# Attention's products as column tiles of 32, and the experts' inner weights loaded during the choice

**Profile.** How to read it: one execution, slowest core, us unless ns; L and a number is a source line. 1 busy time by engine, 2 the same in 40 slices (tenths; PEclk the granted TensorE clock), 3 DMA queues, 4 the chain that set the end, 5 groups by cost and what they waited for, 6 DMA issues and landing times. The chain is left out here.

```text
span 4576.9 us, 118852 instructions
## 1 busy us (share of the span) xinstructions
PE 3981.2 (87%) x49552; PEld 2526.1 (55%) x49552; DVE 3057.2 (67%) x5402; ACT 2329.0 (51%) x3872; POOL 2370.9 (52%) x1536
## 2 busy tenths in 40 slices
PE   4499788999999997479979799699999999997799
PEld 2366454333333334246647444487788778886577
DVE  6411255888888875731146476699999899997575
ACT  2122143677777772022235477667777776763233
POOL 1154444222222224024423255499999999998454
PEclk7799898999999998689989999899999999998899
DMA  7333367565666546233332376533333333342662
GB/s 211 115 52 52 82 230 213 82 94 94 94 93 95 95 80 218 76 110 53 50 70 83 137 279 246 189 90 97 102 99 87 102 101 96 96 100 88 248 225 79
DMA packets 339597, 549.36 MB, mean 120 GB/s; under 512 B 55489, under 2 KB 239201, under 8 KB 339041
## 3 DMA queue, kind: packets, MB, share of 16 engines
q1 hardware_dynamic: 285552, 467.46, 38.6%
q0 software_dynamic: 24576, 34.10, 4.6%
q10 hardware_dynamic: 28912, 40.02, 2.4%
HBM read 335.69 MB, written 212.32 MB: 120 GB/s over the span
## 5 line engine op out<-in xcount | busy, mean ns | idle before, releaser
L2542 POOL TENSOR_TENSOR s_hc<-s_hs,s_ct 128x1024 f32<-128x1024 f32 x512 | 1214.7, 2386 | 64.6 <-DVE s_hs L2521 49.6
L2521 DVE TENSOR_TENSOR_SCAN s_hs<-s_dA,s_psB 128x1024 f32<-128x1024 f32 x512 | 1168.5, 2286 | 98.9 <-PE s_psB L2445 26.2
L2445 PE MATMUL s_psB<-s_diag,s_duT 128*32 128x128 f32 x32768 | 966.0, 274 | 72.6 <-DVE s_hs L2521 45.0
L2445 PEld LDWEIGHTS s_psB<-s_diag,s_duT 128*32 128x32 f32 x32768 | 913.6, 110 | 174.2 <-issue 90.3
L1392 DVE CUSTOM_DVE_ANT_0 a_masked<-a_psM,k_later 128x1024 f32<-128x1024 f32 (+7 forms) x1024 | 724.7, 750 | 145.8 <-PE a_psM L1450 143.1
L1374 ACT ACTIVATE a_wt<-a_psE 128x512 f32<-128x512 f32 (+1 forms) x1216 | 625.0, 579 | 268.6 <-PE a_psE L1476 259.1
L2386 ACT ACTIVATE s_dA<-s_dlt,s_aneg 128x1024 f32<-128x1024 f32 x512 | 587.8, 1148 | 340.8 <-DVE s_hs L2521 334.5
L1353 POOL TENSOR_SCALAR_AFFINE_SELECT a_wt<-a_wt 128x512 f32<-128x512 f32 x256 | 162.3, 634 | 693.3 <-ACT a_wt L1374 693.3
L2366 ACT ACTIVATE s_diag<-s_ident,s_bt 128x128 f32<-128x128 f32 x956 | 317.6, 388 | 13.4 <-ACT s_ys L2375 13.4
L1450 PE MATMUL a_psM<-a_kst,a_qst 96*128 96x512 bf16 (+3 forms) x1152 | 306.1, 330 | 14.8 <-DVE a_mx L1392 10.8
L1476 PE MATMUL a_psE<-a_qst,a_kst 99*128 99x512 bf16 (+3 forms) x1152 | 308.7, 329 | 6.7 <-ACT a_wt L1374 6.4
(11 more groups left out here) (368 smaller groups left out, 6193.6 us busy)
## 6 DMA issues: line engine op xcount, KB each, us to landing
s_dlt<-dd SPq DMA_DIRECT2D x128, 512.0 KB
a_qst<-qs SPq DMA_DIRECT2D x144, 128.0 KB
a_kst<-ks SPq DMA_DIRECT2D x144, 128.0 KB
yd<-s_ys ACTq DMA_DIRECT2D x33, 512.0 KB
vs<-a_va ACTq DMA_DIRECT2D x32, 512.0 KB, 3.6
zsd<-s_zs SPq DMA_DIRECT2D x32, 512.0 KB, 2.7
ucd<-s_uc SPq DMA_DIRECT2D x8, 2048.0 KB, 10.3
dd<-s_dl SPq DMA_DIRECT2D x32, 512.0 KB, 3.6
```

The lines of the kernel that those rows point to most:

```text
L2445: ins = pe.matmul(psB[s][DG * m:DG * (m + 1), c * P:(c + 1) * P], duT[j % 2][:, c, DG * r:DG * (r + 1)], diag[:, place(NB * g + m, u), c, ...
L2521: dve.tensor_tensor_scan(hs[k % 2][:, :], dA[k % 2][:, :], psB[s][:, :], 0.0, ALU.mult, ALU.add).then_inc(scanned, 1)
L2542: pool.tensor_tensor(hc[NB * (g % 2) + r][:, :], hs[k % 2][:, :], ct[:, g, :], ALU.mult).then_inc(weighed, 1)
```

**Old kernel.**

| what | before |
|---|---|
| time, median of 3 | 4580.02 us |
| profiled execution, its time / its span | 4578.64 / 4576.9 us |
| TensorE products, busy | 3981.2 us (87%) |
| VectorE, busy | 3057.2 us (67%) |
| ScalarE, busy | 2329.0 us (51%) |
| GpSimd, busy | 2370.9 us (52%) |
| attention, 1200 to 1400 us: TensorE / VectorE / ScalarE busy | 192.08 / 170.09 / 142.51 us of 200 |
| attention, 1200 to 1400 us: granted TensorE clock, DMA share | 1.00, 0.61 |
| experts' stage, 240 to 360 us: TensorE busy, granted clock | 120.00 of 120 us, 1.00 |

**Reference program.**

```python
def attention(x, w_qkv, w_out, b_out):
    q, k, v = split(einsum('btd,de->bte', x, w_qkv))       # 16 heads, Hd = 16
    logits = einsum('bhqd,bhkd->bhqk', q, k) * Hd ** -0.5
    attn = softmax(logits + (1 - tril) * -1e10)
    return einsum('bhqk,bhkd->bhqd', attn, v) @ w_out + b_out

def experts(x, Wr, br, W_up, b_up, W_down, b_down):
    S = softmax(x @ Wr + br)
    G, idx = top_k(S.T, n_tok // 8)                         # per expert
    mid = silu(einsum('keh,ehf->kef', x[idx], W_up[group]) + b_up[group])
    out = einsum('kef,efh->keh', mid, W_down) + b_down      # f = 682
    return zeros.at[idx].add(G[..., None] * out)
```

**Patch.** Three things change. In attention, every product psM and psE, and the one that turns the maxima (`parts`), is made as four (three) products of 32 output partitions each instead of one of 128 (96), as those of psO are. The inner weights and biases of all experts are loaded by the choice stage, after its own transfers; the experts' stage gathers its first rows ahead of its fills and starts the loads of the outer weights when these rows have landed; it uses the identity that is already in place. In `down` the four 43-row products stand together at the head, and the 128-row products run bank by bank.

```diff
@@ attention, TensorE
+QC = AUG                      # 32
-                        ins = pe.matmul(psM[:, place[u] + c:place[u] + c + r], qst[g % HG][0:SK, x, j * P:(j + 1) * P],
-                                        kst[g % HG][0:SK, x, c:c + r], start=True, stop=True)
+                        for m in range(0, P, QC):
+                            ins = pe.matmul(psM[m:m + QC, place[u] + c:place[u] + c + r],
+                                            qst[g % HG][0:SK, x, j * P + m:j * P + m + QC],
+                                            kst[g % HG][0:SK, x, c:c + r], start=True, stop=True)
...
-                        ins = pe.matmul(psE[s % NE][:, x * (q1 - q0):(x + 1) * (q1 - q0)],
-                                        kst[g % HG][0:SK + PARTS, x0 + x, kt * P:(kt + 1) * P],
-                                        qst[g % HG][0:SK + PARTS, x0 + x, q0:q1], start=True, stop=True)
+                        for m in range(0, P, QC):
+                            ins = pe.matmul(psE[s % NE][m:m + QC, x * (q1 - q0):(x + 1) * (q1 - q0)],
+                                            kst[g % HG][0:SK + PARTS, x0 + x, kt * P + m:kt * P + m + QC],
+                                            qst[g % HG][0:SK + PARTS, x0 + x, q0:q1], start=True, stop=True)
@@ moe_choose, SyncE
+                sp.wait_ge(v_loaded, 64)
+                for dst, src in inner:
+                    sp.dma_start(dst, src).then_inc(inner_loaded, 16)
...
+                sp.wait_ge(inner_loaded, 16 * len(inner))
@@ moe_ffn, SyncE
-                sp.dma_start(ident[:, :], consts["ident"]).then_inc(ident_loaded, 16)
-                sp.dma_start(bu[:, :, :].rearrange("p g f -> p (g f)"), bup).then_inc(bu_loaded, 16)
-                sp.dma_start(bu_hi[HI:HI + FR, :], bup[0:FR, :]).then_inc(bu_loaded, 16)
+                sp.wait_ge(g_loaded[0], 16 * HT)
                 for e in range(E):
-                    if e % GS == 0:
-                        sp.dma_start(wup[:, e // GS, :, :],
-                                     Wup.rearrange("g (h p) f -> g p h f", p=P)[e // GS]).then_inc(wup_loaded[e // GS], 16)
@@ moe_ffn, GpSimd
-                for u in range(2):
-                    pool.memset(mid[u][:, FT - 1, :], 1.0).then_inc(ones_ready, 1)
...
-                for n in range(AHEAD):
+                gather(0)
+                for u in range(2):
+                    pool.memset(mid[u][:, FT - 1, :], 1.0).then_inc(ones_ready, 1)
+                for n in range(1, AHEAD):
                     gather(n)
@@ moe_ffn, TensorE, down(n)
                     for j in range(2):
-
                         for k in range(2):
                             lo, c = HI * k, slice(j * P, (j + 1) * P)
                             wd = wdn_hi[lo:lo + FR + 1, e, :] if k else wdn[0:FR + 1, e, FT - 1, :]
-                            pe.matmul(outer(n)[k][:, j * D:(j + 1) * D], mid[u][lo:lo + FR + 1, FT - 1, c], wd, start=True, stop=False)
-                        for k in range(2):
+                            pe.matmul(outer(n)[k][:, j * D:(j + 1) * D], mid[u][lo:lo + FR + 1, FT - 1, c], wd,
+                                      start=(j == 0), stop=False)
+                    for k in range(2):
+                        for j in range(2):
                             t = 2 * k + j
                             for f in range(FT - 1):
                                 ins = pe.matmul(outer(n)[k][:, j * D:(j + 1) * D], mid[u][:, f, t * P:(t + 1) * P],
-                                                wdn[:, e, f, :], start=False, stop=(f == FT - 2))
-                            if j == 1:
-                                ins.then_inc(down_ready, 1)
+                                                wdn[:, e, f, :], start=False, stop=(j == 1 and f == FT - 2))
+                        ins.then_inc(down_ready, 1)
```

More of the change, by code:

```diff
@@ L33 @@
 ROW = D + E
+HI = 64
 def hold(eng, sem, value, passed):
@@ L144, in moe @@
         fixed = {n: a.sb(n, shape, dt) for n, shape, dt in fixed}
+        wup, bu, bu_hi = a.sb("wup", [P, NG, DH, F]), a.sb("bu", [P, NG, FT]), a.sb("bu_hi", [P, NG * FT])
+        inner = [(wup[:, g, :, :], Wup.rearrange("g (h p) f -> g p h f", p=P)[g]) for g in range(NG)]
+        inner += [(bu[:, :, :].rearrange("p g f -> p (g f)"), bup), (bu_hi[HI:HI + FR, :], bup[0:FR, :])]
         moe_router(nc, tag + "r", x_in, x_out, xn_dram, Wr, br, consts, logit, fixed, front)
-        moe_choose(nc, tag + "c", xn_dram, logit, slots, None if front else (x_out, x_in), **fixed)
-        moe_ffn(nc, tag + "f", x_out, xn_dram, Wup, bup, Wdown, bdown, consts, slots)
+        moe_choose(nc, tag + "c", xn_dram, logit, slots, None if front else (x_out, x_in), inner, **fixed)
+        moe_ffn(nc, tag + "f", x_out, xn_dram, wup, bu, bu_hi, Wdown, bdown, fixed["ident"], slots)
 def moe_router(nc, tag, x_in, x_out, xn_dram, Wr, br, consts, logit, fixed, front):
@@ L432, in _, with moe_choose @@
                 logits(B - 1)
-def moe_choose(nc, tag, xn_dram, logit, slots, passing, ident, same16, below16, pcol, trow):
+def moe_choose(nc, tag, xn_dram, logit, slots, passing, inner, ident, same16, below16, pcol, trow):
     with ExitStack() as ctx:
@@ L483, in moe_choose @@
         lo_ready = a.sem("lo_ready")
-        d_step, passed_on = a.sem("d_step"), a.sem("passed_on")
+        d_step, passed_on, inner_loaded = a.sem("d_step"), a.sem("passed_on"), a.sem("inner_loaded")
         STEPS = 30
@@ L499, in _ @@
                              Srow[:, :, :]).then_inc(s_stored, 16)
+                sp.wait_ge(v_loaded, 64)
+                for dst, src in inner:
+                    sp.dma_start(dst, src).then_inc(inner_loaded, 16)
                 if passing:
-                    sp.wait_ge(v_loaded, 64)
                     for b in range(B):
@@ L643, in _, with moe_ffn @@
                 link.wait()
-def moe_ffn(nc, tag, x_out, xn_dram, Wup, bup, Wdown, bdown, consts, slots):
-    HI = 64
+def moe_ffn(nc, tag, x_out, xn_dram, wup, bu, bu_hi, Wdown, bdown, ident, slots):
     HALF, HT = 512, 4
@@ L659, in moe_ffn @@
         a = Pool_(nc, ctx, tag)
-        ident = a.sb("ident", [P, P])
-        wup = a.sb("wup", [P, NG, DH, F])
-        bu = a.sb("bu", [P, NG, FT])
         wdn = a.sb("wdn", [P, E, FT, D])
         wdn_hi = a.sb("wdn_hi", [P, E, D])
-        bu_hi = a.sb("bu_hi", [P, NG * FT])
         g = [a.sb(f"g{u}", [P, HT, ROW]) for u in range(AHEAD)]
@@ L673, in moe_ffn @@
         psD = [a.ps(f"psD{k}", [P, BANK]) for k in range(2)]
-        ident_loaded, bu_loaded, ones_ready = a.sem("ident_loaded"), a.sem("bu_loaded"), a.sem("ones_ready")
-        wup_loaded, wdn_loaded = a.sems("wup_loaded", NG), a.sems("wdn_loaded", E)
+        ones_ready, wdn_loaded = a.sem("ones_ready"), a.sems("wdn_loaded", E)
         g_loaded = a.sems("g_loaded", AHEAD)
@@ L754, in _ @@
                 act.wait_ge(ones_ready, 2)
-                act.wait_ge(bu_loaded, 32)
                 def inner(n, f):
@@ L821, in up @@
                     pe.wait_ge(gT_ready, DH * n + DH)
-                    pe.wait_ge(wup_loaded[grp], 16)
                     for f in range(FT):
@@ L853, in down @@
                                 ins = pe.matmul(outer(n)[k][:, j * D:(j + 1) * D], mid[u][:, f, t * P:(t + 1) * P],
-                                                wdn[:, e, f, :], start=False, stop=(f == FT - 2))
-                            if j == 1:
-                                ins.then_inc(down_ready, 1)
-                pe.wait_ge(ident_loaded, 16)
+                                                wdn[:, e, f, :], start=False, stop=(j == 1 and f == FT - 2))
+                        ins.then_inc(down_ready, 1)
                 turn(0)
@@ L1458, in parts @@
                     pe.wait_ge(m_used, free[u])
-                    pe.matmul(psM[0:PARTS * GH * LT, place[u]:place[u] + P], mp[:, :, :].rearrange("p k n -> p (k n)"),
-                              identb[:, :], start=True, stop=True).then_inc(m_ready, 1)
+                    for m in range(0, PARTS * GH * LT, QC):
+                        ins = pe.matmul(psM[m:m + QC, place[u]:place[u] + P],
+                                        mp[:, :, :].rearrange("p k n -> p (k n)")[:, m:m + QC],
+                                        identb[:, :], start=True, stop=True)
+                    ins.then_inc(m_ready, 1)
                 def maxima(s):
```

**After the run.** New time over old: 0.992, so faster.

The changed kernel takes 4545.9 us (median of 4 runs, 4543.34 to 4548.57) against 4580.86 us of the kernel before on the same chip: 0.992 of it, 95% interval 0.9905 to 0.9934, or 35 us less. Forecast were 65 us less, with a range that holds the measured time.

A forecast was written before the change was run, and what follows sets the result against it. The prediction took attention as bound by TensorE, with VectorE close behind. From 4580 us it took 50 for attention and 14 for the experts, giving 4516 us; predicted 4515 us, range 4455 to 4568.

The forecast's parts named there:

- the term of attention: Attention, all products in one shape: net gain between 38 and 77 us, taken as 50 us.
- The turns between shapes of product: Attention, around psO's 32-column products: 0.2 us lost per block, 384 blocks, 77 us expected to go.
- The price of more instructions: Attention's narrower sets: extra weight load and product pairs at 29.5 ns each give back at worst 39 us.
- the experts' part: Both experts' stages: earlier first transposes 4 us, twice, and 43-row products standing together 6 us; 14 us less in all.
- The rival, that VectorE takes the gain: Attention: VectorE's own handshakes leave part of the 38 to 77 us unused, so 50 us; no chance of its own given.
- The new order of the outer products: Experts' outer products: 43-row products together save two turns in each of 32 blocks, 0.2 us a pair, 6 us.
- The earlier start of the stage: Experts' stage, first transposes: waits for gathered rows sharing queues with weights, and the fill ahead, go away; 4 us, twice.
- The strongest way to a slower kernel: Attention: four bf16 streams not side by side, or issue above 29.5 ns a pair; adds 154 us, 4643 us; slower 0.09.

**Why the prediction was right in its range and too high in its gain.**

Forecast were 4515 us from 4580, in a range of 4455 to 4568; measured were 4545.9 against 4580.9. The direction and the range held. The gain of 35 us is 54% of the 65 forecast, and it is made up differently: the term of attention was too high and that of the experts too low. The range held because it was wide; the narrower bounds that the forecast gave for attention alone, 38 to 77 us, did not.

**The turns between shapes of product: right, in attention.** The forecast took 0.2 us from each of 384 blocks of the float32 products that stand between 128-column bf16 products, as they started 0.31 us after the product ahead (others 0.21) and the next one started 0.07 us before their end (others 0.17). After the change both gaps are those of neighbours of one shape, 0.22 and 0.17 us. With the loads of queries, keys and values left out of both kernels, so that all but one of the stops are gone, TensorE was busy 834 us in attention in place of 904: 70 us less, where 77 were forecast. The Trainium skill, "TensorEngine Tiling (Array Packing)", section "Key Properties", says that a change of tiling mode drains the engine; the trace agrees, with 0.1 us on either side.

**The price of more instructions: the right worry at the wrong place.** The forecast charged up to 39 us for sets of narrow products, at 29.5 ns a pair of weight load and product. Those 29.5 ns were taken from float32 products of 128 columns, and they are near the pace at which such products stream: attention's own float32 products of 512 columns follow each other in 0.86 us for eight, which is 27 ns for each 128 columns. The new bf16 sets of 128 columns run at 14 ns a pair, no slower than before, and the term is nothing. The price that was paid is in the supply of instructions, and the forecast had no term for it. This is the step that failed: "Attention's net is between 38 and 77 us ... 50 us", where attention took 15.5 us less in the profiled executions (954.6 to 939.1) and, with its tiles changed alone, the kernel 20 us less.

**The main cause of the small gain in attention** is that TensorE ran out of instructions. It uses them up 2.5 times as fast (15,460 pairs in 942 us, 6,180 in 958 before), and they come in packets of 16.4 KB over the same DMA engines as the data. Every 28 us the loads of a later group hold these engines near full for some 14 us; ahead of one stop no packet of TensorE's instructions set out for 13 us. TensorE ran dry 11 times, for 19.1 us together, each time at the same place of the count of its instructions modulo 256, which is one packet, and went on 1.3 to 2.0 us after a packet had landed. Behind six of the stops the granted clock was 0.50 (1.2 GHz) for 3.4 to 10.2 us.

With these loads left out the changed kernel took 4514.7 us, with one stop, and the kernel before 4583.4: 69 us apart, and 35 with the loads. The burst costs the changed kernel 31 us and the kernel before nothing (1.0004, 0.9995 to 1.0014). In the traces of attention these are 30 us: 18 of stops, 18 of products that took longer at the low clock, less some 6 by which other waits grew without the loads. Of the 69 us the experts' part is 20, so attention is worth 49 when its instructions arrive (43 by its stretch in the traces, 951.9 to 909.2 us), near the 50 of the forecast.

**The rival, that VectorE takes the gain,** was a part of the forecast (50 of up to 77 us), and that part was right. TensorE's idle time put down to VectorE's maxima grew from 28.9 us to 48.7 with the loads left out, so 20 of the 70 us that its products saved went there. It does not explain the 31 us that were lost beyond that: without the loads VectorE got through 5% more instructions in the same 600 us.

**The experts' part: too low, 14 against 20 us.** The new order of the outer products alone saved 12.8 us (ratio 0.997, 0.996 to 0.998) where 6 were forecast: the pair of turns there costs 0.40 us in a half of an expert, not 0.2. The four 43-row products together take 1.06 us to the next, where two pairs took 0.63 each, and the large products behind them 8.74 us in one block where they took 8.93 in two. The price was carried over from attention's products, 32 columns wide and all rows deep, to products of 43 rows, and covered only one of the two places. The earlier start of the stage gave 4.2 us in the second layer and 6.0 in the first, 4 each forecast. In the second layer the first gathered rows took 2.8 us at the median to land, in place of 6.2; they and the weights are on two DMA queues (q0 and q1), so what they share are the engines and not, as the forecast had it, the queue. The experts' part alone saved 20 us in all (0.9956, 0.994 to 0.9973), a little less than these terms together.

**The strongest way to a slower kernel,** four bf16 streams that don't run side by side, did not come about: four products of 512 columns and 32 output partitions take 0.22 us, as one of 128 did.

**What to carry to other kernels.**

Cutting a product into tiles buys overlap with instructions. Compare not only the issue rate with the streaming time, but the rate at which TensorE's instruction stream is used (here 16.4 KB every 8 us, one packet) with how long bulk loads may hold the DMA engines (here 14 us): idle time put down to issue, in the middle of a set of products, at the end of a burst, with the clock at half behind it, is how it shows. A pair of turns between shapes costs TensorE 0.2 to 0.4 us here; gathering products of one shape saves it without one more instruction, and the 12.8 us of that reordering were the surest part of this change.

**What was not expected of the hardware.**

- TensorE starved of instructions in the middle of a run of products, for 0.5 to 3.1 us a time, at the end of bursts of loads (96% of the DMA engines' time in 12 us ahead of one stop). All 21 such stops of four kernels stand a whole multiple of 256 instructions apart.
- Sixteen pairs of weight load and bf16 product, 32 output partitions and 128 columns each, took 0.22 us: 14 ns a pair.
- Behind a stop of 2.5 us the granted clock was 0.50 instead of 1.00 in the next 4 us, and behind stops of 2.0 and 1.7 us as well, but not behind one of 1.9 us.
